# A decoder layer with NF4 weights on one core: work of the attention steps put in another order and on another engine

### Which function is being tuned?

```python
x = layernorm(x + attn(x, wq, wk, wv, wo))            # rope, causal; block selection keeps all blocks
x = layernorm(x + xattn(x, ctx, Wq, Wkv_expand, Wout))
x = layernorm(x + ffn(x, w1, w2, w3))
# nf4_roundtrip(w):
scalers = max(abs(blocks of 64))                      # bf16
q = clip(round((scalers - mean) * qf), -128, 127)     # qf = 128 / absmax of 64 centred scalers
idx = argmin(abs(block / scaler - NF4))               # 16 levels
w' = NF4[idx] * (bf16(q / qf) + mean)
# ffn: h = silu(x @ w1.T) * (x @ w2.T); h @ w3.T
```

### What was edited?

Passes: in batches 1 and 2 the fourth pass (k = 3) of the rounds at p = 3, 4 and 5 runs on ScalarE. SyncE asks for the round and for the stacks of three steps ahead before it waits for and stores the reciprocals at (0,3), the dequantised scalers at (1,0) and their rows at (1,0) and (1,5). GpSimd asks for the residual at p = 5, not 6 (p = 7 in batch 4 stays), and converts the eighth piece of the feed-forward weights behind the last step, not in step (7,6). VectorE quantises the scalers at (0,6), not (0,5), and at p = 2 runs spread (the layer norm's mean, variance and reciprocal root: some 18 small operations) behind the fourth pass, not ahead of it.

```diff
--- before.py
+++ after.py
@@ -116,7 +116,7 @@
 def scalar_passes(u):
 
     b, p = divmod(u + FIRST_ROUND, NP)
-    return (0, 1) if u < SELF_ROUNDS and b < B - 1 and p in (3, 4) else (0,)
+    return {3: (0, 1, 3), 4: (0, 1, 3), 5: (0, 3)}.get(p, (0,)) if u < SELF_ROUNDS and b < B - 1 else (0,)
 
 
 def halved(b, p):
@@ -526,6 +526,10 @@
                         for done in piece_out:
                             sp.wait_ge(done, 8 * PIECES)
                     nxt = after(b, p, SLOTS - 1)
+                    if round_of(b, p) is not None:
+                        load_round(round_of(b, p))
+                    if nxt and pairs(*nxt) >= SLOTS:
+                        load_stacks(*nxt)
                     if (b, p) == (0, 3):
                         sp.wait_ge(st_free, FREED["rec",])
                         for w in range(NW):
@@ -540,10 +544,6 @@
                         scaler_rows(0)
                     if (b, p) == (1, 5):
                         scaler_rows(1)
-                    if round_of(b, p) is not None:
-                        load_round(round_of(b, p))
-                    if nxt and pairs(*nxt) >= SLOTS:
-                        load_stacks(*nxt)
                     if p == 4 and b > 0:
                         store(b - 1)
                     if (b, p) == (NB - 1, 5):
@@ -857,7 +857,7 @@
                     if b == B and p in (6, 7):
                         k = slice(2 * (p - 6), 2 * (p - 6) + 2)
                         lo_of_weights(p - 2, wl[:, k, 1024:1536], y[:, k, :], wh[:, k, 1024:1536])
-                    if p == (7 if b == B else 6):
+                    if p == (7 if b == B else 5):
                         if b == B:
                             pool.wait_ge(w_lo, 6)
                         if b == 0:
@@ -866,10 +866,10 @@
                     if (b, p) == (NB - 1, 1):
                         for k in range(3):
                             ffn_load(k)
-                    for k in {1: range(0, 3), 2: (3,), 3: (4,), 4: (5,), 5: (6,), 6: (7,)}.get(p, ()) if b == NB - 1 else ():
+                    for k in {1: range(0, 3), 2: (3,), 3: (4,), 4: (5,), 5: (6,)}.get(p, ()) if b == NB - 1 else ():
                         ffn_convert(k)
             weighed(KT * NB - 1)
-            for k in range(8, len(PIECES_F)):
+            for k in range(7, len(PIECES_F)):
                 ffn_convert(k)
 
         @block.tensor
@@ -1692,7 +1692,7 @@
                         rows_of_scalers()
                     if (b, p) == (0, 4):
                         centre_scalers()
-                    if (b, p) == (0, 5):
+                    if (b, p) == (0, 6):
                         quantise_scalers()
                     if (b, p) == (0, 7):
                         order_dequantised()
@@ -1707,11 +1707,11 @@
                         add_residual(b - 1, 1)
                     if p % 2 == 0 and pairs(b, p) > 0:
                         over_sums(G)
-                    if p == 2 and b > 0:
-                        spread(range(TT))
                     if (b, p) == (0, 2):
                         reciprocals()
                     exceeds(u, (3,))
+                    if p == 2 and b > 0:
+                        spread(range(TT))
                     if crossed(b + 1):
                         for what in made(b + 1, p)[:-1]:
                             cut_raw(b + 1, what)
```

### Where does the old version spend its time?

How to read it: one execution, slowest core, us unless ns; L and a number is a source line. 1 busy time by engine, 2 the same in 40 slices (tenths; PEclk the granted TensorE clock), 3 DMA queues, 4 the chain that set the end, 5 groups by cost and what they waited for, 6 DMA issues and landing times.

```text
span 1247.9 us, 17419 instructions
## 1 busy us (share of the span) xinstructions
PE 1065.0 (85%) x6248; PEld 686.0 (55%) x6248; DVE 789.1 (63%) x1570; ACT 462.7 (37%) x574; POOL 464.1 (37%) x500
## 2 busy tenths in 40 slices
PE   6888679888888977998898888888977999999995
PEld 4545335444544444456455555554633788888884
DVE  6786645865577548754875886686494744545444
ACT  3333243344344452553565364455444121212110
POOL 4537782885467645312244233232435500000000
PEclk9798799898989889999899899999978999999998
DMA  5722354367444663462477455455545310201010
GB/s 202 217 42 61 104 163 116 98 186 199 108 119 131 177 164 105 131 130 61 118 191 179 99 157 139 103 146 154 145 115 163 105 51 1 102 1 68 1 68 34
DMA packets 81809, 145.13 MB, mean 116 GB/s; under 512 B 14984, under 2 KB 31728, under 8 KB 81468
## 3 DMA queue, kind: packets, MB, share of 16 engines
q1 hardware_dynamic: 68812, 104.03, 31.7%
q0 software_dynamic: 11888, 39.73, 10.8%
q10 hardware_dynamic: 1024, 0.26, 0.1%
HBM read 78.09 MB, written 23.73 MB: 82 GB/s over the span
## 4 chain that ended last, share of the span: by engine, by line
PE 62%; DVE 19%; ACT 5%; DMA 5%; issue 4%; POOL 2%; SPq 2%; ACTq 1%; DVEq 0%; POOLq 0%
PE att_pv L959 11%; PE att_scores_T L1201 6%; PE att_scores_T L886 6%; PE att_scores L1171 6%; PE att_pv L1171 6%; PE att_scores L902 6%; PE att_scores_T L887 6%; PE att_scores_T L888 6%; PE att_scores_T L935 4%; PE att_scores_T L1061 3%; ACT att_probs L1327 3%; DVE att_scores L1492 2%; DVE att_nf_zone L1637 2%; DVE att_mx L1497 2%; DMA att_k_stack<-att_k_lo 2%
## 5 line engine op out<-in xcount | busy, mean ns | idle before, releaser
L1327 ACT ACTIVATE att_probs<-att_scores_T 128x1024 f32<-128x1024 f32 (+2 forms) x256 | 218.9, 884 | 326.5 <-PE att_scores_T L935 323.9
L959 PE MATMUL att_pv<-att_probs,att_v 128*32 128x512 f32 (+3 forms) x1024 | 223.7, 562 | 4.7 <-POOL att_probs L741 4.3
L1497 DVE TENSOR_REDUCE att_mx<-att_scores 128x2 f32<-128x1024 f32 x124 | 151.7, 1223 | 116.0 <-PE att_scores L902 115.0
L959 PE MATMUL att_pv<-att_probs,att_ones 128*32 128x512 f32 (+3 forms) x1024 | 223.6, 562 | 0.0
L902 PE MATMUL att_scores<-att_k_stack,att_q_stack 96*128 96x256 f32 (+1 forms) x504 | 170.7, 417 | 47.7 <-DVE att_mx L1497 28.2
L935 PE MATMUL att_scores_T<-att_q_stack,att_k_stack 97*128 97x512 f32 (+2 forms) x512 | 150.5, 409 | 8.7 <-DMA att_q_stack<-att_m_rows 4.8
L1492 DVE CUSTOM_DVE_ANT_0 att_scores<-att_scores,att_cmask 128x128 f32<-128x128 f32 (+3 forms) x256 | 120.8, 511 | 51.9 <-PE att_scores L902 51.5
L741 POOL TENSOR_SCALAR_AFFINE_SELECT att_probs<-att_probs 128x256 f32<-128x256 f32 x128 | 59.1, 461 | 243.2 <-ACT att_probs L1327 240.8
L902 PEld LDWEIGHTS att_scores<-att_k_stack,att_q_stack 96*128 96x128 f32 x504 | 92.6, 204 | 92.6 <-DVE att_mx L1497 36.3
L935 PEld LDWEIGHTS att_scores_T<-att_q_stack,att_k_stack 97*128 97x128 f32 x512 | 93.7, 206 | 53.9 <-issue 17.9
L959 PEld LDWEIGHTS att_pv<-att_probs,att_v 128*32 128x32 f32 x1024 | 51.9, 116 | 118.4 <-issue 92.4
(11 more groups left out here) (250 smaller groups left out, 2212.2 us busy)
## 6 DMA issues: line engine op xcount, KB each, us to landing
att_q_stack<-att_q_hi SPq DMA_DIRECT2D x128, 128.0 KB, 3.1
att_probs<-nf_x SPq DMA_DIRECT2D x28, 352.0 KB, 3.5
att_nf_home<-nf_reciprocals POOLq DMA_DIRECT2D x48, 176.0 KB, 4.2
att_q_stack<-att_q_lo SPq DMA_DIRECT2D x64, 128.0 KB, 3.5
att_k_stack<-att_k_hi SPq DMA_DIRECT2D x64, 128.0 KB, 3.5
att_nf_home<-nf_x SPq DMA_DIRECT2D x20, 352.0 KB, 3.6
w_nf<-att_nf_zone SPq DMA_DIRECT2D x192, 22.0 KB, 2.5
att_k_stack<-att_k_hi SPq DMA_DIRECT2D x64, 64.0 KB, 3.1
```

What stands on the lines that cost most here:

```text
L959: last = T.matmul(pv[HD * j:HD * j + HD, sums, q0:S], lhs, pr[:, at:at + S - q0], start=(t == 0), stop=(t == TT - 1))
L1327: A.activation(probs_of(b, r)[:, 1024 * h:1024 * h + w], bank[:, 0:w], ACT.Exp, scale=SCALE).then_inc(st_free, 1)
L1497: V.tensor_reduce(mx[:, p % 2, :].rearrange("p (r t) -> p r t", r=2)[:, :, t], sco[:, :, :], AX.X, ALU.max).then_inc(sc_free, 1)
```

### What were the times without the change?

| | |
|---|---|
| measured time, median of 3 (range) | 1260.67 us (1260.26 to 1261.78) |
| profiled execution's own time, its span | 1249.8 us, 1247.9 us |
| TensorE matmul busy | 1065.0 us (85%) |
| VectorE busy | 789.1 us (63%) |
| ScalarE busy | 462.7 us (37%) |
| GpSimd busy | 464.1 us (37%) |
| mean granted TensorE clock | 0.931 |
| batches 0 to 3, 4 to 7, feed-forward (about) | up to 540 us, 540 to 964 us, from 964 us |

### Faster or slower?

New time over old: 0.9757, so faster.

The kernel before takes 1261.2 us (1260.3 to 1266.2), the changed one 1232.1 us (1228.1 to 1234.0). The ratio is 0.9757, with a 95% interval of 0.9722 to 0.9792: 29.2 us by the medians. The execution that was profiled before took 1249.8 us, 11 us under its kernel's median, so the two traces differ by 17.8 us and not by 29; they are compared here step by step, and 11 us of the measured gain can't be placed in them.

The account below looks back on a forecast made before the run. TensorE, busy 85% of the span, was taken to bound the kernel, with gains from its waits: 5 + 8 + 4 + 3 + 2 + 2.5 = 24.5 us, less 3; 1260.7 - 21.5 gives 1239 us, range 1229 to 1251.

Parts of the forecast that it names:

- Residual one step earlier: Step (1,7) and a second place: waits for att_m_rows, 4.8 us in two places, counted gone; 4 us with slow matmuls after.
- Quantisation one step later: TensorE's 10.2 us wait behind quantise_scalers: operations meet a mostly idle GpSimd but still delay the sums; 5 us counted.
- Stacks ahead of the stores: The 6.7 us wait for att_k_stack goes, with some 2 us of slow matmuls behind it; 8 us counted.
- Spread behind the fourth pass: Rounding waits (28.2 us in 8) mostly move to the next scores, which need scale_rounded; 3 us over seven steps.
- Passes on ScalarE: Six passes given to ScalarE free VectorE beside a busy GpSimd; 2 us.
- End: GpSimd's last steps without residual and one conversion: most of the 4.3 us wait for att_probs goes; 2.5 us.
- The 3 us taken off for new waits: Deduction from the summed gain of 24.5 us for waits that come up behind those removed; 3 us.

### Why was the prediction right, and where its sizes were off?

The forecast was 1239 us (1229 to 1251); measured were 1232.1. Direction and range held, and the gain came out at 29.2 us and not 21.5. The main cause of the gain is that TensorE no longer stands, and then runs at a lower clock, behind transfers and scalar work that were put beside its critical steps. The largest single part is the residual's 1 MB load: with it alone put back, the changed kernel takes 1246.1 us and not 1232.1; with it alone moved, the kernel before takes 1249.3 us and not 1257.0. The two moves of the scalers' work come next: with the quantisation alone put back 1239.9 us, with the stores alone ahead of the loads again 1236.9 us. These two differences, 7.8 and 4.8 us, are within the intervals of the times.

The total came nearer than its parts. The residual's gain was counted at less than a third of what it cost to put back, and losses of 18 us between the two traces, in batches 3 to 5, were not in the sum. The traces themselves differ by only 17.8 us, so where the rest of the 29.2 us lies is known from the medians alone.

- **Residual one step earlier: forecast 4 us, the step that was mis-sized.** It cost 14.0 us to put back and gave 7.7 us alone. The forecast took the idle time of TensorE behind the small row transfer (4.8 us in two places) and some slow matmuls, and counted less than both. The traces show 4.8 and 5.1 us in the last steps of batches 1 and 2, over half of it slower matmuls (the granted clock fell to 0.50 behind the wait, and stayed at 1.00 after the change), and a third place that it did not have, at the end of batch 6, where a transfer of weights of 6.93 us made a pass late and TensorE wait 4.3 us (0.6 after). These three places win 3.6 to 6.1 us each in all six traces with the load at its new place. The forecast also missed the cost: near the end of batch 3 the earlier load makes the stacks late and takes 1.4 to 4.7 us back, and in batch 5 up to 7.8 us (7.4 in the changed kernel, with a transfer of 7.15 us).
- **Quantisation one step later: forecast 5 us of a 10.2 us wait.** Between the two traces it is 9.1 us won and 4.2 given back, as forecast, but in part by luck: in two other executions with the same program up to there nothing was given back at once, and 9.0 and 8.5 us were lost a step later, where TensorE waits 7.2 and 6.4 us for the dequantised scalers, and won again in the step behind it. Put back alone it cost 7.8 us. The reason given, that the operations meet an idle GpSimd a step later, holds for three of five in the changed kernel's trace: they took 1.55, 2.40, 2.44, 2.65 and 2.58 us before and 2.00, 2.44, 0.65, 0.56 and 0.55 us after, the first two still beside GpSimd's cast and low part of the queries, which end at 147.2 us, 0.2 us before the third begins. The Trainium skill, "SBUF — State Buffer", section "Who interferes with whom", has VectorE and GpSimd share one port pair, with an exclusive lock, and contend for it when VectorE has two SBUF inputs or runs in a mode with two ports; the jump from 2.4 to 0.6 us as GpSimd falls idle agrees.
- **Stacks ahead of the stores: forecast 8 us.** The 6.7 us wait is gone, and the two traces are 8.0 us apart in these steps; putting the order back cost 4.8 us, as with the quantisation moved the stall fell on a row transfer (3.0 us) and was shorter. How much belongs to this part and how much to the quantisation differs between executions; both together are 10 to 13 us ahead at the end of these steps, and 13 were forecast.
- **Spread behind the fourth pass: forecast 3 us.** Putting it back cost 3.8 us, inside the noise. The argument held: the rounding matmuls' wait of 3.67 us became a wait of 3.65 us of the next scores, because scale_rounded, which frees the bank, stands behind the same VectorE work. With spread put back, waits for passes and for scale_rounded come to 46.2 us over the whole trace, and to 46.4 without. The 28.2 us of rounding waits were the largest row of the list and worth almost nothing.
- **Passes on ScalarE: forecast 2 us.** Not settled: with them put back the kernel took 1225.7 us in one run and 1243.2 in another. The traces show TensorE's wait 1.3 us shorter (3.5 and not 4.8) in one step each of batches 1 and 2, the ones at p = 5.
- **End: forecast 2.5 us.** The wait of the weighing for GpSimd's masks goes from 4.3 to 0.9 us, and from the last transpose of the row maxima to the end it is 291.1 us and not 294.9: 3.8 us. With the residual alone moved, or alone put back, this wait is 2.4 us, so both parts share in it.
- **The 3 us taken off for new waits** were too few: batch 3 and batch 5 lose 2.1 and 7.4 us where the earlier load meets the stacks, and 8.5 us more go between these two places, for which no cause was found. The four parts put back one by one add up to 30.4 us, with the passes and the end not among them: they overlap, and are not a sum.

### What carries over to other kernels?

A large load that nobody waits for has a place all the same: ask which small transfers run beside it, and put it in a step with other work to cover them, in every batch, as the same move can win in one and lose in another. Before moving work to end a wait, follow the resource that the waiting engine needs next; where it is released by the same work, the wait only changes its name. Count the slow stretch behind an idle one with it: here it was about as much again.

### What did the runs show that was not expected?

- A small transfer beside a 1 MB load took 9.72 us. TensorE stood for 2.6 us of it and lost 4.8 us by the step's end, since the granted clock fell to 0.50 behind the wait. In batch 5 a wait of 3.5 to 4.2 us went with a clock of 0.87 over 41 us and 7 to 8 us lost.
- Whether the stall of batch 5 came seems to hang on half a microsecond in the order of two requests, so changes far away (passes in batches 1 and 2) can move the time by 7 us. In six kernels the stack's transfer took 3.08 us where the load was asked for 0.09 us ahead of it, 5.74 us with 0.31, and 6.87 to 8.88 us with 0.55 to 1.18.
- The same program spends its time differently from execution to execution: TensorE's wait for the dequantised scalers was 0.7, 6.4 and 7.2 us in three traces that had the same program up to there. A wait that appears in one trace with an edit is not yet the edit's. Executions of the kernel before, 1246.5 to 1261.4 us on one chip, vary as much as most parts of this change are worth.
